# Opening the feed-forward's first batch inside the attention's last batch

**Profile.** The page is one execution under the profiler, slowest core; times in us unless marked ns, Lnnn a source line. Parts: engine busy times, 40 slices in busy tenths (PEclk is TensorE's granted clock), DMA queues, the critical chain, the costliest instruction groups (busy, mean ns, idle before and its releaser), DMA issues. The chain is left out here.

```text
span 2864.7 us, 51001 instructions
## 1 busy us (share of the span) xinstructions
PE 2718.9 (95%) x15264; PEld 2119.0 (74%) x15264; DVE 1780.6 (62%) x3832; ACT 2013.9 (70%) x3481; POOL 373.8 (13%) x487
## 2 busy tenths in 40 slices
PE   6899999999999999999999999958999999999999
PEld 5676776777767777777677776637888888888887
DVE  5566656666566565665666656547666766676664
ACT  5777878777778787877777777736555655565553
POOL 1011111111111111111111111111110011001110
PEclk9999999999999999999999999979999999999999
DMA  5233323333333233332433333323323332333231
GB/s 157 68 89 104 104 73 104 91 99 93 82 106 98 82 93 98 92 103 66 115 84 96 92 88 95 86 77 126 107 89 137 108 107 88 134 108 110 88 130 47
DMA packets 139064, 280.13 MB, mean 98 GB/s; under 512 B 37248, under 2 KB 37248, under 8 KB 138816
## 3 DMA queue, kind: packets, MB, share of 16 engines
q1 hardware_dynamic: 116688, 206.78, 24.0%
q0 software_dynamic: 22256, 72.12, 8.5%
HBM read 144.55 MB, written 33.55 MB: 62 GB/s over the span
## 5 line engine op out<-in xcount | busy, mean ns | idle before, releaser
L532 DVE CUSTOM_DVE_ANT_0 a_prob<-a_psS,a_maskb 128x512 f32<-128x512 f32 x1024 | 666.5, 689 | 684.1 <-PE a_psS L344 654.3
L465 ACT ACTIVATE a_prob<-a_prob,a_nbias 128x512 f32<-128x512 f32 x1024 | 732.0, 717 | 111.0 <-DVE a_nbias L532 96.3
L474 ACT ACTIVATE a_pT<-a_psT 128x1024 f32<-128x1024 f32 x512 | 523.4, 1022 | 113.8 <-PE a_psT L352 109.8
L352 PE MATMUL a_psT<-a_ident,a_prob 128*128 128x128 f32 x4096 | 543.1, 276 | 55.3 <-ACT a_pT L474 53.7
L352 PEld LDWEIGHTS a_psT<-a_ident,a_prob 128*128 128x128 f32 x4096 | 472.2, 142 | 135.1 <-ACT a_pT L474 72.5
L344 PE MATMUL a_psS<-a_k_stack,a_q_stack 96*128 96x512 f32 x1024 | 373.5, 443 | 20.9 <-DMA a_k_stack<-a_k_st_lo 13.0
L363 PE MATMUL a_psC<-a_pT,a_v 128*32 128x512 f32 x2048 | 234.8, 599 | 7.1 <-ACT a_pT L474 7.1
L862 PE MATMUL f_lin<-f_xnT_hi,f_w_hi 128*128 128x512 f32 x512 | 200.0, 391 | 13.3 <-DVE f_w_lo L1072 13.3
L862 PE MATMUL f_lin<-f_hT_hi,f_w_hi 128*128 128x512 f32 x512 | 204.7, 400 | 0.0
L862 PE MATMUL f_lin<-f_hT_hi,f_w_lo 128*128 128x512 f32 x512 | 200.0, 391 | 0.0
L862 PE MATMUL f_lin<-f_xnT_lo,f_w_hi 128*128 128x512 f32 x512 | 199.8, 390 | 0.0
(11 more groups left out here) (147 smaller groups left out, 4643.4 us busy)
## 6 DMA issues: line engine op xcount, KB each, us to landing
f_raw<-in_L_ffn_W SPq DMA_DIRECT2D x128, 512.0 KB, 5.7
a_q_stack<-a_q_st_hi SPq DMA_DIRECT2D x512, 64.0 KB, 2.0
a_k_stack<-a_k_st_hi SPq DMA_DIRECT2D x512, 64.0 KB, 2.0
a_tile<-in_x POOLq DMA_DIRECT2D x96, 256.0 KB, 4.2
a_tile<-in_ctx POOLq DMA_DIRECT2D x64, 256.0 KB, 2.9
a_q_stack<-a_q_st_lo SPq DMA_DIRECT2D x256, 64.0 KB, 2.0
a_k_stack<-a_k_st_lo SPq DMA_DIRECT2D x256, 64.0 KB, 2.0
f_base<-x SPq DMA_DIRECT2D x16, 1024.0 KB, 5.6
```

The source lines that it names most:

```text
L352: mm = nc.tensor.transpose(psT[:, qt % 2, kt * P:(kt + 1) * P], prob[:, qt, kt * P:(kt + 1) * P], ident[:])
L465: nc.scalar.activation(prob[:, qt], prob[:, qt], ACT.Exp, bias=nbias[:, h % 2, qt:qt + 1], scale=-1.0, accum_out=rsum[:, qt, h:h + 1]).the ...
L474: nc.scalar.activation(out, psT[:].rearrange("p q (k c) -> p q k c", k=TT), ACT.Copy).then_inc(t_evac, 1)
L532: nc.vector.tensor_tensor_reduce(prob[:, qt], psS[:, qt % 2], maskb[:, qt], -SCALE, 3e38, ALU.add, ALU.min, nbias[:, h % 2, qt:qt + 1]).th ...
```

**Old kernel.**

| | before |
|---|---|
| median of 3 runs | 2858.23 us |
| profiled execution, time / span | 2866.24 us / 2864.7 us |
| PE busy | 2718.9 us (95%) |
| DVE busy | 1780.6 us (62%) |
| ACT busy | 2013.9 us (70%) |
| POOL busy | 373.8 us (13%) |
| last attention product starts | 1902.60 us |
| first feed-forward product starts | 1938.31 us |

**Reference program.**

```python
h1 = xattn(layernorm(x), ctx, mask)             # 16 heads of 32, weights Wq, Wk, Wv, Wo (512 x 512)
x1 = x + tanh(g_xattn[0]) * h1
y = layernorm(x1)
logits = gelu(y[:, -1] @ Wp1 + bp1) @ Wp2 + bp2 # Wp1 512 x 128, Wp2 128 x 8
sel = argmax(softmax(logits))                   # one expert for each batch
h = gelu(y @ W1[sel] + b1[sel])                 # 512 x 1024
out = (h @ W2[sel] + b2[sel]) @ Wo + bo         # 1024 x 512, 512 x 512
result = x1 + tanh(g_ffn[0]) * (y + 0.3 * out)
```

**Modification.** Both phases now share one block. The attention's programs call a hook at the end of each slot of the last batch and of the finishing turn; the number handed over is the slot (0 to 31 in the last batch, 32 and up in the finishing turn). The feed-forward's preparation of batch 0 hangs on these hooks:

- SP loads x1 of batch 0 ahead of the last group's stacking, and the feed-forward's Wo after it.
- POOL builds its constants and rstd of batch 0 at the end of its part of the last batch.
- DVE takes the statistics in slot 21, normalises in 25, and evacuates the transposes in slots 27 to 30, both halves of them (ACT did the upper half before).
- PE transposes in 27 to 30, and routes in 31 and 32; ACT does the router's Gelu and the gate's Tanh in 31, and the router's Exp in 32.
- ACT splits Wo and all of W1 at slot 33; DVE splits Wo and the first W1 chunk at slot 36 and the other three at 41, 46 and 48, between the reads of the attention's output products.
- W2 is split after the attention's programs have ended.
- In the first batch, DVE takes the statistics of batch 1 ahead of the hidden layer and normalises after the first hidden tile (after the fourth before). POOL adds the bias to batch 0 only after W2 is split, and ahead of rstd of batch 1.

The feed-forward's tensors are reordered so that they lie over attention tensors that are free by then. The core of the diff:

```diff
@@ attention, SP @@
                 for g in range(1, NG) if cur else ():
+                    if not nxt and g == NG - 1:
+                        opening(0)
                     for j in range(G):
                         stack_head(i, g, j)
...
+                if cur and not nxt:
+                    opening(1)
@@ attention, PE, ACT and DVE: end of each slot @@
+                    if not nxt:
+                        opening(slot if cur else 2 * H + slot)
@@ feed-forward, POOL @@
+                else:
                     pool.wait_ge(bo_ready, 1)
+                    pool.wait_ge(w2_split, CHUNKS - DT)
@@ feed-forward, PE @@
-            pe.wait_ge(ident_ready, 2)
-            pe.wait_ge(consts_in, 16 * 6)
-            for t in TURNED:
-                turn(0, t)
-            route_hidden(0)
-            route_logits(0)
-            pe.wait_ge(wo_split, 1)
+                if opening == 27:
+                    pe.wait_ge(ident_ready, 2)
+                    pe.wait_ge(*ends["wo before"])
+                    pe.wait_ge(*ends["last k"])
+                if 27 <= opening <= 30:
+                    if opening > 28:
+                        pe.wait_ge(xt_evac, opening - 28)
+                    turn(0, TURNED[opening - 27], free[0 if opening % 2 else 2])
+                if opening == 31:
+                    pe.wait_ge(consts_in, 16 * 6)
+                    pe.wait_ge(xt_evac, TT)
+                    route_hidden(0)
+                if opening == 32:
+                    route_logits(0)
...
+                            if t == 0 and j == BANKS - 2:
+                                pe.wait_ge(*ends["reads"])
@@ feed-forward, ACT @@
+                if opening == 31:
+                    act.wait_ge(consts_in, 16 * 6)
+                    route_hidden(0)
+                    nc.scalar.activation(gate[:, 1:2], gate[:, 0:1], ACT.Tanh).then_inc(gate_ready, 1)
+                if opening == 32:
+                    route_exp(0)
+                if opening == 33:
+                    act.wait_ge(wo_in, 16)
+                    nc.scalar.activation(wo[0][:], wo_raw, ACT.Copy).then_inc(wo_hi, 1)
+                    for c in range(DT):
+                        weights(0, c)
...
+            act.wait_ge(*ends["values"])
+            for c in range(DT, CHUNKS):
                 weights(0, c)
@@ feed-forward, DVE @@
+                first = isinstance(b, int) and b == 0
+                if first:
+                    statistics(1, 1)
                 for j in range(FT):
                     hidden(b, j)
-                    if nxt and j == 0:
+                    if nxt and j == 0 and not first:
                         statistics(b + 1, 1 - par)
-                    if nxt and j == 3:
+                    if nxt and j == (0 if first else 3):
                         normalise(b + 1, 1 - par)
...
+                if opening == 21:
+                    dve.wait_ge(*ends["products"])
+                    statistics(0, 0)
+                if opening == 25:
+                    normalise(0, 0)
...
+                if 27 <= opening <= 30:
+                    turned(0, TURNED[opening - 27], free[0 if opening % 2 else 2])
+                if opening == 32:
+                    route_logits(0)
+                    route_choice(0)
+                if opening == 36:
+                    dve.wait_ge(wo_hi, 1)
+                    nc.vector.tensor_tensor(wo[1][:], wo_raw, wo[0][:].bitcast(F32), ALU.subtract).then_inc(wo_split, 1)
+                    weights(0, 0)
+                if opening in (41, 46, 48):
+                    weights(0, 1 + (41, 46, 48).index(opening))
...
             bases(0, 0)
-            for c in range(CHUNKS):
+            dve.wait_ge(*ends["values"])
+            for c in range(DT, CHUNKS):
                 weights(0, c)
```

More of the change, by code:

```diff
@@ L46, in three_products @@
     return ((lhs[0], rhs[0]), (lhs[0], rhs[1]), (lhs[1], rhs[0]))
+class Attention:
+    pass
 def attention_phase(nc, x, ctx_in, mask, g_xattn, Wq, bq, Wk, bk, Wv, bv, Wo, bo, x1):
@@ L62, in attention_phase @@
     assert T == 512 and D == 512 and G == 4 and TT == 4 and DT == 4
+    sems = ExitStack()
     with ExitStack() as st:
@@ L71, in sem @@
         def sem(name):
-            return st.enter_context(nc.semaphore("a_" + name))
+            return sems.enter_context(nc.semaphore("a_" + name))
         def halves(name, shape):
@@ L134, in attention_phase @@
             sem(n) for n in ("bn_done", "mv_done", "vare_done", "rstd_done", "ln_done"))
-        block = st.enter_context(nc.Block())
         def n_tile(n, h, qt):
@@ L208, in iterations, with sync @@
             body(NB, True, False, False)
-        @block.sync
-        def _(sp):
+        def sync(sp, opening):
             for k, w in enumerate((Wq, Wk, Wv, Wo)):
@@ L235, in body, with gpsimd @@
                     stack_head(i + 1, 0, j)
+                if cur and not nxt:
+                    opening(1)
             iterations(sp, body)
[L238 to L242, removed]
+        def gpsimd(pool, opening):
             identity(nc, pool, ident, ident_ready)
@@ L324, in body, with tensor @@
                         load_ctx(i + 1, t)
+                elif cur:
+                    opening()
             iterations(pool, body)
-        @block.tensor
-        def _(pe):
+        def tensor(pe, opening):
             last = {}
@@ L445, in body, with scalar @@
                         transposes(i, h, 0)
+                    if not nxt:
+                        opening(slot if cur else 2 * H + slot)
             pe.wait_ge(ident_ready, 2)
             iterations(pe, body)
-        @block.scalar
-        def _(act):
+        def scalar(act, opening):
             def upper(k):
@@ L513, in body, with vector @@
                         keep_transposed(i, h, 0)
+                    if not nxt:
+                        opening(slot if cur else 2 * H + slot)
             iterations(act, body)
-        @block.vector
-        def _(dve):
+        def vector(dve, opening):
             def lower(k):
@@ L638, in body @@
                         masks(i + 1, 0)
+                    if not nxt:
+                        opening(slot if cur else 2 * H + slot)
             iterations(dve, body)
+        ends = {"values": (av_full, NB * NG), "products": (qk_full, n_qk(NB - 1, NG - 1, 1)), "v": (v_full, NB * TT),
+                "reads": (wo_evac, NB * TT), "wo": (wo_full, NB * TT), "last k": (qk_evac, n_qk(NB - 1, NG - 1, 1)),
+                "wo before": (wo_evac, (NB - 1) * TT)}
+        stacks_read = [(stacked[j], 16 * 2 * BLK * NB * NG) for j in range(G)]
+        Attention.programs = sync, gpsimd, tensor, scalar, vector
+        Attention.sems, Attention.ends, Attention.stacks_read, Attention.x1_stored, Attention.lin = sems, ends, stacks_read, x1_stored, lin
 def feed_forward_phase(nc, x1, g_ffn, Wp1, bp1, Wp2, bp2, W1, b1, W2, b2, Wo, bo, out):
@@ L659, in feed_forward_phase @@
     assert T == 512 and D == 512 and NAV == P and E == 8 and NB % 2 == 0 and CHUNKS <= 2 * RAW
+    sems, ends, stacks_read, x1_stored, free = (
+        Attention.sems, Attention.ends, Attention.stacks_read, Attention.x1_stored, Attention.lin)
     with ExitStack() as st:
@@ L668, in sem @@
         def sem(name):
-            return st.enter_context(nc.semaphore("f_" + name))
+            return sems.enter_context(nc.semaphore("f_" + name))
         def halves(name, shape):
             return [sb(name + "_hi", shape, F32R), sb(name + "_lo", shape, F32R)]
-        base = sb("base", [P, 2, TT, D])
-        xn = sb("xn", [P, TT, D])
-        xnT = halves("xnT", [P, DT, T])
         raw = sb("raw", [P, RAW, F])
[L678 to L685, removed]
         wp1, wp2 = sb("wp1", [P, DT, NAV]), sb("wp2", [P, E])
@@ L698, in feed_forward_phase @@
         chance, cmax, chosen = sb("chance", [1, E]), sb("cmax", [1, 8]), sb("chosen", [1, 8], U32)
+        xn = sb("xn", [P, TT, D])
+        base = sb("base", [P, 2, TT, D])
+        eT = halves("eT", [P, DT, T])
+        hid = sb("hid", [P, 2, T])
+        sb("kept_by_attention", [P, 1360])
+        wo_hi_t = sb("wo_hi", [P, DT, D], F32R)
+        w1_hi_t = sb("w1_hi", [P, DT, FT, P], F32R)
+        xnT = halves("xnT", [P, DT, T])
+        w1 = [w1_hi_t, sb("w1_lo", [P, DT, FT, P], F32R)]
+        wo = [wo_hi_t, sb("wo_lo", [P, DT, D], F32R)]
+        w2 = halves("w2", [P, FT, DT, P])
+        hT = halves("hT", [P, FT, T])
+        wo_raw = raw[:, RAW - 2:RAW].rearrange("p c f -> p (c f)").rearrange("p (t n) -> p t n", t=DT)
         lin = [ps(f"lin{k}", [P, T]) for k in range(BANKS)]
@@ L760, in split, with sync @@
             return (w1_split, n * DT + c + 1) if c < DT else (w2_split, n * (CHUNKS - DT) + c - DT + 1)
-        @block.sync
-        def _(sp):
+        def sync(sp, opening=None):
             def load_x1(n, par):
@@ L794, in body @@
                     sp.dma_start(out[b, t * P:(t + 1) * P], base[:, par, t]).then_inc(stored[par], 16)
-            load_x1(0, 0)
```

(118 more changed lines are left out.)

**After the run.** Run time went down by 1.1%.

The changed kernel took 2825.89 us (median of 4 runs, 2822.23 to 2828.95) against 2859.13 us for the kernel before in the same comparison (2851.9 to 2864.78). The ratio is 0.9885, with a 95% interval of 0.9863 to 0.9906: 33 us less, or 27 to 39 us by the interval. The profiled execution took 2822.23 us, its span is 2820.7 us.

The account below looks back on a forecast made before the run. PE was taken to bound the kernel almost everywhere except the seam; 34.6 - 3 - 2 - 3 + 2 = 28.6 us gained gave about 2830 us, range 2820 to 2841 us, with 0.94 for faster.

Parts of the forecast that it names:

- the main cause: Between last attention product and first feed-forward product: moving the serial chain into the last batch removes 34.6 us.
- the longer last batch: Attention's last batch: 3 us from DVE blocks holding up ACT and 2 us from table loads, 5 us said.
- the first feed-forward batch: First feed-forward batch: 3 us more from POOL's bias adds, about 2 us back from PE's clock, 1 us longer said.
- The feared way to the other side: Last batch from slot 21: DVE blocks stall the exponentials, splits end after the output products; some 2870 us, slower 0.02.
- The splits fit between the output products: Attention's last four output products: DVE fits one Wo split and four W1 splits between them, about 2.5 us each.
- 3 us because DVE's added blocks hold up ACT: Last batch: some 10 us more DVE work, in blocks longer than their slack, delays ACT by an estimated 3 us.
- 2 us for the Gelu and Exp tables: Ahead of the last transposed copy: ACT's two table loads, 1.28 us each, delay the values product by about 2 us.
- +3 us for POOL's bias adds: First feed-forward batch: bias adds (5 to 8 us) delay rstd of batch 1, so hidden tiles come 3 us late.
- -2 us for a start at full clock: Start of the feed-forward: PE no longer starts the expert product at half clock, returning about 2 us.

**Why the prediction was right.**

The prediction was 2830 us, 2820 to 2841, a gain of 28.6 us. Measured were 2825.89 us, with a gain of 27 to 39 us by the interval, and in a second comparison 2830.40 us (ratio 0.9899, 0.9868 to 0.9929). The total and the main cause were right. Of the smaller terms, the longer last batch was put too low by 3.3 us and the first feed-forward batch too high by 2.7 us; that the two errors cancelled is luck.

**The main cause: the seam.** It was said that the 34.6 us between the last attention product and the first feed-forward product go. They did: 34.62 and 34.77 us in two profiles of before, -0.16 us in two of the changed kernel. With the one block and the tensors' new places kept, but all of the feed-forward's preparation (load, statistics, routing, expert weights and their splits) put back behind the attention, the seam was 35.90 us and the time 1.0021 of before (0.9997 to 1.0045). So the main cause of the gain is that this preparation runs beside the attention's last batch, and neither the missing end of a block nor the layout is. The feared way to the other side, stalls in every slot that eat up the seam and a split chain that ends too late, did not come: ACT waited for DVE in five to seven places, 6.4 to 6.6 us in all, and the first feed-forward product found its operands done.

**The splits fit between the output products.** It was said that DVE finds room between its reads of the attention's last four output products for one split of Wo and four of W1. Right: it had five splits of 2.2 to 2.3 us there, and PE never waited for one. With the splits alone put back behind the attention, PE waited 7.12 us and the kernel was 11.8 us slower than the changed one (2842.21 against 2830.40 us). The rest, 4.7 us, came behind the first feed-forward product (929.5 against 924.8 us to the end), where PE's granted clock was 0.87 instead of 1.00 over 40 us and DVE's later work was late as well; how much each does is open.

**The last batch gets longer: 5 us said, 8.3 us measured.** This is the step that was mis-sized. The prediction had two terms: 3 us because DVE's added blocks hold up ACT, the limit of that batch, and 2 us for the Gelu and Exp tables that ACT now loads there. It had none for PE's clock.

The statistics, the normalising and the transposes' evacuations were to hold ACT up by 3 us; they did by more than 5. From ACT's last copy of a q product to the end of its last exponential the changed kernel took 45.95 and 43.90 us in two profiles, the kernel before 38.48 and 36.85. ACT's waits for DVE's minima there rose from 1.0 and 0.5 us to 6.6 and 6.4 us; in the kernel with all of the preparation put back they were 1.2 us. Between profiles with nearly the same granted clock the difference is these waits alone: 43.90 us (clock 0.92) against 38.48 us (0.91) of before is 5.4 us, and 45.95 us (0.81) against 40.73 us (0.83) of the kernel with the preparation put back is 5.2 us. The remaining 1.9 us of the 7.3 us by which the means differ go with the lower granted clock.

The reason given for the 3 us, blocks longer than the slack, was not the whole. With the statistics and the normalising cut to one tile a slot, the waits were 7.1 us and the stretch 44.91 us. The wait of 1.9 us behind the block of statistics was gone there, but PE now waited 1.80 us for the transfer that stacks k for the last heads. It lands 3.8 us after its issue beside the parameters of the feed-forward that POOL now loads there, and 2.0 us after it without them. Most of the rest, 4.5 of the 7.1 us (4.2 of 6.6 in the changed kernel), lies in the four slots with the transposes, where each slot's minima stand in line behind two evacuations and a wait for PE. Averaged slack (DVE 13.26 of 20 us busy) shows none of this.

The two tables cost next to nothing. From the last exponential to the end of the last output product it took 1.0 us longer than before (24.60 against 23.56), but it took 24.52 us in the kernel with the preparation put back, which loads no table there. What the two kernels share is the granted clock, 0.86 against 0.93 of before: the last eight transposes on PE took 1.48 and 1.81 us in the changed kernel and 1.94 us in the kernel with the preparation put back, against 1.07 us before. Why the clock is lower there is open. This is how the loads lie in ACT's timeline of the changed kernel:

```profile
1871.44 1.00 ACT L480 ACTIVATE a_pT<-a_psT 128x1024 f32<-128x1024 f32 x1
1872.46 1.28 ACT L1007 ACT_TABLE_LOAD   x1
...
1873.75 0.26 ACT L1007 ACTIVATE f_nav<-f_psR,f_bp_c 128x1 f32<-128x1 f32 x1
1873.91 0.19 ACT L1056 ACTIVATE f_gate<-f_gate 128x1 f32<-128x1 f32 x1
...
1874.10 1.02 ACT L480 ACTIVATE a_pT<-a_psT 128x1024 f32<-128x1024 f32 x1
1875.14 1.28 ACT L1011 ACT_TABLE_LOAD   x1
```

The first load lies in the time in which ACT waits for the last transposes anyway: 1.66 and 1.97 us from copy to copy in the two profiles, against 1.25 us before and 2.12 us without any load in the kernel with the preparation put back. The second load lies behind the last copy, beside the values product. The Trainium skill (ScalarE: Activation LUTs, What ACT_TABLE_LOAD costs) puts the load at about 1283 ns and a drain of about 1380 ns on top. The 1.28 us of the load agree; no drain of that length shows here, since the load starts 0.02 us after the copy ends and the Gelu starts 0.01 us after the load.

**The first feed-forward batch: 1 us longer said, 1.7 us shorter measured.** The prediction had +3 us for POOL's bias adds ahead of rstd of batch 1, and -2 us for a start at full clock. The start at full clock is there: the first nine products took 3.67 us before and 2.08 us after, 1.6 us. The +3 us were wrong. The term counted what the adds hold up, and not what DVE gains when they no longer run beside it: the four bases take 2.73 us instead of 4.76, and W2 is split 13 us after the first product. DVE did wait for rstd of batch 1, as said, but only 1.21 us, and no idle time of PE came of it: the 2.67 us ahead of the transposes of batch 1 are down to 0.39. With the adds put back to their early place, the first feed-forward product to the end took 3.0 us longer (927.8 against 924.8 us), not less. So the term had the wrong sign: what was booked as a cost saves about 3 us in this arrangement. What taking the statistics of batch 1 earlier adds to that was not measured apart.

The sum by the terms, means of two profiles each, is -34.9 + 8.3 - 1.7, which is -28.2 us before rounding, as against -28.6 predicted. It lies within the interval of the first comparison (27 to 39 us less), whose 33 us are 5 us more. The distance is no part of the change as far as the profiles tell: the attention's loop before the change acts reached the same instruction at 1825.5 and 1836.5 us in two profiles of the changed kernel, and at 1841.7 and 1836.9 us in two of before.

**What to carry to other kernels.**

Where two phases of a kernel each keep PE busy but a serial chain lies between them, find the chain's first and last instruction and put it into the earlier phase; its length is the most that this can give (here 34.9 us, of which 28.2 were left), and a stretch where one engine has few instructions (here DVE between output products) can take the costly end of the chain. Price the host phase by its own order, not by mean slack: here 10.9 us of added DVE work, in a phase that DVE did not limit, and the loads moved with it cost 5.2 to 5.4 us. Before putting a longer stretch down to the work in it, compare it at the same granted clock: that took 1.9 us off this cost, and the whole of the one that the table loads seemed to have. Compare profiles by distances between the same instructions, since absolute times carry the chance of all that ran before.

**What the runs showed of the hardware.**

- DVE's operations on two tensors in SBUF and POOL's additions slow each other: the four bases took 2.73 us alone and 4.81 us beside POOL, the W2 splits 7.63 and 9.66 us, POOL's four additions 5.05 us and 7.95 us. The Trainium skill (GPSIMD Engine Reference, Specifications) says that the two share their SBUF interfaces and contend where a DVE instruction has two SBUF inputs; the rows agree.
- The pace of the same loop on one core varies from execution to execution, and goes with the granted clock. Up to the last q copy, eight profiles of programs with the same attention loop took 1825.5 to 1841.7 us, before any of the moved work on PE, ACT or DVE has run, and the kernel before ranged from 2840.49 us (mean granted clock 0.992) to 2868.05 us (0.982) in 21 runs.
- The values product of 32 matmuls takes 3.64 us at full clock and 4.67 to 5.96 us where the granted clock over it is 0.77 to 0.60. A short wait right ahead of it does not tell which: the product took 3.64 us behind 1.28 us of idle time in the kernel before, and 5.20 us behind 0.26 us in the changed kernel.
- A small transfer takes longer beside others: a stacking transfer of 64 KB in the last batch landed 2.0 us after its issue in the kernel before, and 3.8 to 3.9 us after it where POOL's loads of the feed-forward's parameters ran beside it.
- Two ACT table loads of 1.28 us each delayed nothing measurable, one beside PE's last transposes and one beside the values product: the stretch with them took 24.60 us, the same stretch without them 24.52 us, both at a granted clock of 0.86.
